# A second block in one VectorE pass in layer 1 of a graph network, and four instructions moved

## The edit

`WHOLE` goes from 1 to 2, and with it `EDGES` from 3 to 2. On GpSimd rstd of `at(-2)` moves ahead of elu's sum, on ScalarE the copy of h of `at(3)` ahead of elu, and on VectorE the column terms of `at(2)` move from ahead of the weights to behind the column sums, and the column weight to the end of the slot.

```diff
-WHOLE = 1
+WHOLE = 2
 EDGES = C - WHOLE
@@ gpsimd attention_slot
                 if at(1) and at(1).l == 1:
                     mask_rows(at(1))
+                rstd_early = at(-2) and at(-2).l == 1 and at(-1) and at(-1).l == 1
+                if rstd_early:
+                    find_rstd(at(-2))
                 if at(-1) and at(-1).l == 1:
                     elu_low(at(-1))
...
-                if at(-2):
+                if at(-2) and not rstd_early:
                     find_rstd(at(-2))
@@ scalar attention_slot
                     take_rows(at(1))
+                near_column_layer = any(at(k) and at(k).l == 1 for k in (1, -2))
+                h_early = at(1) and at(1).l == 1 and at(-1) and at(-1).l == 1
+                if h_early:
+                    take_h(at(3))
                 if at(-1) and at(-1).l == 1:
                     elu(at(-1))
...
-                near_column_layer = any(at(k) and at(k).l == 1 for k in (1, -2))
-                if near_column_layer:
+                if h_early:
+                    take_xT(at(4))
+                elif near_column_layer:
                     take_next(at)
@@ vector attention_slot
                     edges(at(1))
-                if at(2) and at(2).l == 1:
-                    node_terms(at(2))
                 if at(3) and at(1) and at(1).l == 1:
                     own_max(at(3))
...
                 if at(2) and at(2).l == 1:
-                    column_weight(at(2))
+                    node_terms(at(2))
                 if at(1) and at(1).l == 1:
                     column_factors(at(1))
...
                     aggregate(at(-1))
+                if at(2) and at(2).l == 1:
+                    column_weight(at(2))
```

## The computation

```python
h = x @ W                                   # (512, 128)
e = leaky_relu((h @ a1)[:, None] + (h @ a2)[None, :], 0.2)
att = softmax(where(adj > 0, e, NEG_BIG), axis=0)
x = layernorm(x + elu(att @ h))
```

## Where the time went without the edit

| | before |
|---|---|
| time, median of 3 (lowest to highest) | 422.88 us (422.0 to 424.48) |
| profiled execution: its time, its span | 423.79 us, 421.6 us |
| VectorE busy | 362.9 us (86%) |
| TensorE matmul busy | 364.0 us (86%) |
| ScalarE busy | 310.0 us (74%) |
| GpSimd busy | 296.6 us (70%) |
| elu sums of layer 1 (L1084, 16 of them), first and last start | 139.4 us, 250.2 us |

### Profiler output for the unedited kernel

One profiled execution on the slowest core, in us unless ns is written; L12 is line 12 of the kernel. 1 busy time (PEld: TensorE's weight loads), 2 busy tenths in 40 slices (PEclk: granted clock), 3 DMA queues, 4 the chain that ended last, 5 costly groups with the idle time before them and its releaser, 6 DMA issues. The chain is left out here.

```text
span 421.6 us, 9211 instructions
## 1 busy us (share of the span) xinstructions
PE 364.0 (86%) x2786; PEld 323.0 (77%) x2793; DVE 362.9 (86%) x1390; ACT 310.0 (74%) x832; POOL 296.6 (70%) x367
## 2 busy tenths in 40 slices
PE   7759999999978788887879799999998789899970
PEld 7659999999968778786778789898898785555550
DVE  0537989999999999999999987998998997899982
ACT  2747999999766776755876877687786737888865
POOL 5335898778676675675565676777776865899994
PEclk9999999999989898999889999999999989999995
DMA  6999873000000000000000000000000000012122
GB/s 173 200 247 253 194 156 56 2 1 2 2 1 2 1 2 1 2 2 1 2 1 2 1 2 2 1 2 2 0 2 3 0 2 1 2 75 79 75 75 104
DMA packets 8755, 18.19 MB, mean 43 GB/s; under 512 B 1280, under 2 KB 2560, under 8 KB 8704
## 3 DMA queue, kind: packets, MB, share of 16 engines
q0 software_dynamic: 2304, 8.39, 10.6%
q1 hardware_dynamic: 5280, 8.72, 5.8%
q10 hardware_dynamic: 1120, 0.46, 0.5%
HBM read 21.76 MB, written 4.19 MB: 62 GB/s over the span
## 5 line engine op out<-in xcount | busy, mean ns | idle before, releaser
L530 PE MATMUL o_ps<-h_scaled,PT 128*128 128x129 f32 (+1 forms) x1536 | 186.5, 281 | 1.3 <-DVE PT L1014 1.0
L530 PEld LDWEIGHTS o_ps<-h_scaled,PT 128*128 128x128 f32 x1536 | 181.8, 198 | 2.7 <-DVE PT L1014 1.2
L1014 DVE SCALAR_TENSOR_TENSOR PT<-rows_ps,factors,MT 128x512 f32<-128x512 f32 x128 | 88.7, 736 | 0.1
L769 ACT ACTIVATE X<-y,rstd 128x128 f32<-128x128 f32 x192 | 60.9, 389 | 29.3 <-POOL rstd L297 29.3
L467 PE MATMUL h_ps<-wx,xT 128*128 128x130 f32 x384 | 56.7, 294 | 21.4 <-DVE smax L963 19.2
L297 POOL TENSOR_TENSOR rstd<-var_eps,neg_half 128x4 f32<-128x4 f32 x64 | 70.0, 1094 | 5.0
L467 PEld LDWEIGHTS h_ps<-wx,xT 128*128 128x128 f32 x384 | 50.8, 202 | 27.6 <-issue 27.4
L1090 DVE BATCH_NORM_STATS2 stats<-y 128x6 f32<-128x128 f32 x256 | 56.0, 280 | 6.7 <-DVE y L1070 0.5
L247 POOL TENSOR_TENSOR mean_term<-h_mean,empty_row 128x512 f32<-128x512 f32 x32 | 38.2, 1193 | 18.7 <-DVE residual L1070 14.2
L312 POOL TENSOR_TENSOR elu_exp<-elu_exp,X 128x512 f32<-128x512 f32 x32 | 40.8, 1274 | 8.3 <-ACT elu_exp L762 8.0
L271 POOL TENSOR_TENSOR h_scaled<-hx,factors 128x516 f32<-128x516 f32 x32 | 35.1, 1096 | 15.0 <-PE o_ps L530 10.0
(11 more groups left out here) (119 smaller groups left out, 647.8 us busy)
## 6 DMA issues: line engine op xcount, KB each, us to landing
MT<-adj_by_j POOLq DMA_DIRECT2D x16, 512.0 KB, 12.6
X<-x SPq DMA_DIRECT2D x16, 256.0 KB, 7.5
out<-X SPq DMA_DIRECT2D x16, 256.0 KB, 2.0
w_rel<-w SPq DMA_DIRECT2D x1, 256.0 KB, 5.2
w_back<-w_by_output ACTq DMA_DIRECT2D x1, 192.0 KB, 3.4
wx<-w_by_input ACTq DMA_DIRECT2D x1, 192.0 KB, 3.7
bias<-b ACTq DMA_DIRECT2D x1, 64.0 KB, 3.2
bias<-b SPq DMA_DIRECT2D x1, 64.0 KB, 6.5
```

Source lines behind the costliest of these rows:

```text
L530: last = pe.matmul(o_ps[it.b][:, ic, first:1 + D], PT[:, it.b, jc, ic * P:(ic + 1) * P], h_scaled[:, it.b, jc, first:1 + D], start=(jc == ...
L769: last = act.activation(X[:, it.g, c, :], y[:, it.b, c, :], ACT.Copy, scale=rstd[:, it.b, c:c + 1])
L1014: dve.scalar_tensor_tensor(out=PT[:, it.b, c, :], in0=rows_ps[:], scalar=factors[:, it.b, 1, c:c + 1], in1=m, op0=ALU.max, op1=ALU.mult, * ...
```

## Measured

Change in run time: +0.96%.

| | before | after |
|---|---|---|
| time, median (lowest to highest) | 423.84 us (421.87 to 425.24) | 428.08 us (427.14 to 429.74) |
| span of the profiled execution | 421.6 us | 427.0 us |
| elu sums of layer 1, first and last start | 139.4, 250.2 us | 140.9, 254.7 us |

Both were timed side by side. The changed kernel takes 1.0096 of the time before (95% interval 1.0068 to 1.0124), so it is slower by about 4 us. The prediction was 414.5 us, with a range of 411 to 420.5 us.

A forecast was written before the change was run, and what follows sets the result against it. VectorE was taken to bound layer 1; a removed edge pass of 0.68 us a graph, less 0.15 to 0.2 for near ties, was put at 0.55, 8.3 us in all: 414.5 us predicted, range 411 to 420.5 us.

The forecast's parts named there:

- VectorE bounds layer 1: Layer 1, 180 to 200 us: VectorE was taken as the bound, busy for 19.52 of 20 us.
- one edge pass of 0.68 us a graph goes: VectorE, layer 1: one of three edge passes removed, 0.68 us a graph, 10.2 us over 15 steps from graph to graph.
- Nothing is added on VectorE: VectorE, layer 1: the column terms only change place, so the removed pass's 0.68 us a graph is saved.
- The transposes and exps of the row term just fit: Layer 1: transposes, both exps and two hand-overs, some 2.1 us, fit beneath VectorE's 2.4 us of other work.
- The round of exps, masks, rstd, scalings, fills and hinge: GpSimd and ScalarE, layer 1: a closed round of about 7.1 us from the first exp on, against VectorE's 6.93 us.
- near tie: Layer 1: closely matched times of round and VectorE, and of row term and VectorE's work, allowed 0.15 to 0.2 us a graph.
- The strongest way to a slower kernel: Round doesn't overlap, elu's 1.2 us on ScalarE in series: 8.3 us in half the graphs, about 429 us; slower overall: 0.09.
- 8.3 us forecast: Whole kernel: the total gain predicted, from 0.55 us gained a graph in layer 1.

## Afterwards

### Why the prediction was wrong

The main cause of the outcome is a collision between GpSimd and VectorE. With a second mask product and rstd ahead of it, GpSimd's elu sum (1.27 us, two SBUF inputs) falls on the first VectorE weight pass that reads both mask and edge from SBUF. That pass takes 1.32 us where the like pass right behind it takes 0.74. Its group went from 744 to 1,038 ns, 9.4 us over layer 1, against 10.2 us saved. With elu's sum cut to 2 of 128 features (0.21 us) in the changed kernel, the pass took 0.75 us, a graph 7.21 us in place of 7.78, and the kernel took 420.44 us against 424.25 before (ratio 0.9905) where the full change has 1.0096; the same cut in the kernel before gave 0.9973, with an interval that holds 1. With its whole work, but with the weight passes that read PSUM put beneath elu's sum, all four passes of a graph took 0.74 us. The page "SBUF — State Buffer" of the Trainium skill, section "Who interferes with whom", says that a VectorE instruction with two SBUF inputs contends with a GpSimd instruction that reads SBUF, and one with at most one SBUF input, outside the two-port modes, does not. This case's traces agree: beneath elu's sum a pass with two SBUF inputs took 1.32 us, and one with an input in PSUM 0.74.

Point by point:

- *VectorE bounds layer 1, and one edge pass of 0.68 us a graph goes.* Right, a little over-sized. Three edge passes in 2.04 us became two in 1.41, 0.63 us less.
- *Nothing is added on VectorE, its column terms are only moved.* This is the step that failed. It counted instructions and left the length of each as it was. GpSimd's elu sum moved from 2.1 to 4.6 us behind the graph's start, onto the first weight pass with two SBUF inputs, and that pass got 0.58 us longer: 0.58 of the 0.63 us gained. The moved column terms were not free either: with the column weight between aggregate and edges the edges start 0.64 us after the aggregate's start and not 0.30, and net of the places left, the move costs about 0.22 us a graph. With the column terms put back to their old places and the rest of the change kept, the kernel took 425.73 us (ratio 1.0038 in place of 1.0096).
- *The transposes and exps of the row term just fit beneath VectorE's factors, sum, statistics and aggregate.* Right in the first seven graphs that VectorE finishes in layer 1, wrong at the entrance into layer 1: there VectorE waited 1.36 and 1.38 us for the rows in two graphs where it had waited 0.17 and not at all before. The first elu sum came 1.5 us later. Two weight passes there also took 1.03 and 1.05 us, beneath GpSimd's residual.
- *The round of exps, masks, rstd, scalings, fills and hinge takes 7.1 us, a near tie that costs 0.15 to 0.2 us a graph.* Not seen in the changed kernel as a cost: with the collision gone a graph took 7.21 us, and 7.61 - 0.63 + 0.22 is 7.20. That is 0.40 us gained a graph and not 0.55, so with elu's sum cut short the kernel still stood some 6 us above 414.5. The forecast's own terms do not give 0.55 either: 0.68 less 0.15 to 0.2 is 0.48 to 0.53, or 7.2 to 8.0 us in 15 steps, and not 8.3. A longer round of the same engines appears in two other orders: 7.53 us with the column terms back and elu's sum cut short, and 7.97 us with rstd behind elu's sum.
- *The strongest way to a slower kernel was that round, with elu's time in series, at 8.3 us in half of the graphs and about 429 us.* The slowdown came from somewhere else, and that 428.08 us was measured is chance. The price doesn't follow from its terms: 0.69 us more in 7.5 graphs is 5.2 us, or 428 us if the other half gains nothing, and 424 us if it gains 0.55 each. The forecast had no rival in which GpSimd's moved work makes a VectorE pass longer, though the kernel before already showed the like: a column term of 128x4 elements that took 0.22 us took 1.29 us when it began as elu's sum did.

So the 8.3 us forecast became -4.2: 0.63 x 15 = 9.5 us of passes saved, against some 8 us lost to the collision, some 4.8 to moved column terms and entrance (0.22 x 15 and 1.5 once), and 0.9 behind layer 1. The 8 us are the difference of two measured ratios; the 4.8 and 9.5 are estimates from one graph's rows, and for the 0.9 no cause is shown. The account is rough by a microsecond or two: the two profiled executions differ by 5.4 us and not 4.2, and with the column terms put back 2.5 us came back and not all of the 4.8. In that order a round over GpSimd and ScalarE holds the graph at 7.53 us, with the long pass and without it.

### What to carry to other kernels

When work is moved on GpSimd, write down for its new place which VectorE instructions run at that time and how many of their inputs are in SBUF; in these traces weight passes with one input in PSUM kept their 0.74 us beneath a GpSimd instruction, and those with two in SBUF did not. When an instruction's mean grows while its shape is the same, look at its single instances in order of time: here the first of two was long and the second was not. Costs on a chain of several engines don't add: with one removed, the next may already stand at the same length, as here, where with the column terms in their old places a graph took 7.53 us with the collision and without it.

### What the runs showed of the hardware that I had not expected

- The collision costs whoever comes second. A VectorE pass that began 0.50 us into GpSimd's elu sum took 1.32 us in place of 0.74; elu's sum that began 0.18 us into such a VectorE pass took 1.70 us in place of 1.27, and the pass kept 0.75. What is lost is a little less than the rest of the first one: 0.58 us of 0.78 left, and 0.43 us of 0.57 left.
- A column term (one SBUF tile and a scalar) was held too, in the kernel before. Its timeline:

```profile
196.67 1.27 POOL L312 TENSOR_TENSOR elu_exp<-elu_exp,X 128x512 f32<-128x512 f32 x1
196.68 1.29 DVE L970 TENSOR_SCALAR col_tmp<-hx,smax 128x4 f32<-128x4 f32 x1
```

  It ended as the sum did, and took 0.22 us in the graph before, where it met nothing. So two SBUF tiles are not the whole condition; which property of this instruction makes it wait was not tried.
- Small instructions are hit as well, and end when the GpSimd instruction that holds them ends. The column weight, 128x4 elements with both inputs in SBUF, took 0.16 us in the kernel before, where GpSimd was idle. Begun 0.95, 0.69 and 0.17 us into a mask product of 1.16 us, in the changed kernel and in two other orders of it, it took 0.23, 0.49 and 1.00 us.
- In the changed kernel statistics of 128x128 tiles (one SBUF input) ran beneath the mask products at the 280 ns of before (281), and edge passes with `rows_ps` at 746 ns in place of 736.
